# A graph network on one core: identity for a bias row, transposes a step ahead, sort digits first and four deep, own scores early

## The chip, the core and the metric

The kernel runs on one core of a Trainium2 chip. TensorE (PE) multiplies matrices out of SBUF into PSUM, VectorE (DVE) and ScalarE (ACT) do elementwise work, GpSimd (POOL) issues the gathers and scatters by index, and SyncE (SP) issues the regular DMAs in program order. Each engine runs its own instruction stream; semaphores order them. The metric is the device time of one execution, in microseconds (us); lower is better.

## The reference

Fifty thousand nodes of 128 features pass through four graph layers, each added to its input and normalized. There are 25000 edges, sorted by destination, so that the edges of one destination are neighbours in the list.

```python
edge_index = jnp.stack([src, dst])
x = _layernorm(x + _L0_gnn_ref(x, edge_index, edge_type_8, ...))   # relational: one matrix per edge type
x = _layernorm(x + _L1_gnn_ref(x, edge_index, ...))                # two mean-aggregating layers
x = _layernorm(x + _L2_gnn_ref(x, src, dst, edge_weight))          # three weighted sparse sums
x = _layernorm(x + _L3_gnn_ref(x, edge_index, ...))                # three attention layers
# one attention layer, self loops added to the edges:
h = (x @ W).reshape(N, H, C)                       # H, C = 4, 32; in the third layer 1, 128
e = leaky_relu(al_s[src] + al_d[dst], 0.2)         # al_s, al_d: h times a_src, a_dst, per head
p = jnp.exp(e - segment_max(e, dst)[dst])
alpha = p / (segment_sum(p, dst)[dst] + 1e-16)
out = segment_sum(h[src] * alpha[:, :, None], dst) + b
```

All of it is float32.

## The kernel before

**Layout.** Edge number p * 196 + t stands on partition p in tile t: 196 tiles (EPP) of 128 edges, whose runs of equal destination go along a partition. Sums by destination are therefore running scans over tiles on VectorE (acc = acc * same + x), with a carry between partitions at the end. A destination's row is kept at the slot of its last edge. Four tiles are a step (TS = 4); there are 50 steps. All other nodes are handled in node passes, in steps of 1024 rows. `pipelined` (L49) writes every engine's stream: for each base step it emits the listed parts with their offsets, so (product, -1) means that this engine does the product of the step before; steps in the middle are a hardware loop over two steps at a time, with a loop jump per two steps.

**Sort (L613 to L866).** An edge's position among the edges of equal or smaller source is wanted. A key is split into a low and a high digit. First a counting loop (`tiles`, L664): per tile VectorE marks both digits as one-hot rows (`hot`, L804, into olo and ohi) and PE multiplies them into a table of counts (psH, L719). VectorE marks tile t only when tile t-2 has been counted, since two of the four buffers are used. Then a loop over pairs of tiles (`pairs`): PE transposes the low digits (psR), spreads keys (psQ), counts the pair (psRun, L746) and looks up the running counts (psL, L753); VectorE adds the pair's counts to the running counts (run, L843), compares keys within the pair (twin, L847, L848), marks the next pair's digits (L829, L830), reduces the comparison, picks the looked-up place (L858) and adds it up (L835). Beside this POOL enters and gathers the numbers of rows, 400 indirect DMAs, and SP clears tables.

**Attention layers (loop over k_ = 0, 1, 2 from L2012).** Each round has three blocks, and all engines meet between blocks. The first gathers the source rows xrow of all 196 tiles on POOL, and beside it runs a node pass: in k_ = 0 the products for nodes without edges, in k_ = 1 and 2 a part of the final normalization (26 and 24 steps; tiles with "fin" in their names: two normalizations a step on VectorE and ScalarE, loads and stores by SP). The second (tiles "r_w_") is a serial chain on VectorE: it spreads each destination's own scores over its edges (both, spread, L2293 to L2300, with a small product psX for runs that cross partitions), forms edge logits e and own logits es, four penalties pen, running maxima forth and back, and exponentials. The third is the slot pass (tiles "r_s_"), for k_ = 0 and 1: per step VectorE weighs the gathered rows, scans them into acc, forms the divisor den, the mean and the node's own part z (L2728); PE transposes mean and z into one bank psT by adding two products with the identity (L2636, L2637), ScalarE rectifies psT into xT (L2657), PE multiplies xT with the next layer's weights into psG (L2645), ScalarE copies psG to tout (L2661), VectorE copies the new scores out of tout (ownal, L2733). In k_ = 1 the third layer's bias goes into psG by a product of one row of ones with one row of b2row (L2644). SP issues, in this order per step, keep(s+1) (the scanned sums to GS, L2599), load(s+2) (the own rows, L2593) and store(s) (tout to the next table, L2603). A scan that enters a half of acc waits until the sums kept from it have landed. In k_ = 2 another block ends the program.

The orders of the third block before the change:

```python
pipelined(sp, [(keep, 1), (load, 2), (store, 0)])
pipelined(pe, [(carry, 1), (product, 0)])      # product: transposes, then xT times weights
pipelined(act, [(product, 0)])                 # rectify into xT, then copy out of psG
```

## Time and profile before

| what | value |
|---|---|
| median of 3 runs | 6718.01 us (6711.86 to 6722.97) |
| the profiled execution | 6724.06 us, span of its records 6722.6 us |
| TensorE, matmuls | 4236.2 us busy |
| VectorE | 4670.8 us busy |
| ScalarE | 3415.1 us busy |
| GpSimd | 3542.9 us busy |
| DMA | 1008.74 MB, mean 150 GB/s |
| mean granted TensorE clock | 0.751 of full speed |

A busy share is a mean over many stages with different bounds, so a stage is read by itself: its stretch of time, what its engines wait for there, and the granted clock. "issue" as a releaser is time in which the profile shows nothing to wait for. Where a timeline merges instructions, the number behind x is their count and the duration spans them all.

### The profile page before, as it was taken

The numbers are of one execution on the slowest core, as the hardware profiler recorded it, in microseconds if no ns is written. First come the engines' busy times: TensorE is split into PE (matmuls) and PEld (weight loads), VectorE is DVE, ScalarE is ACT, GpSimd is POOL, SyncE is SP. The second block draws the span as 40 slices with busy tenths as digits, with TensorE's granted clock in tenths as the row PEclk, the third lists the DMA queues.
The fourth block names the chain that finished last, engine by engine and source line by source line (L and its number), as shares of the span: only waits on it lengthen the run. The fifth ranks groups of instructions, "written<-read, shape, count | busy, mean of one in ns | idle before, by whom it ended". The sixth has DMA issues, their size and how long they took to land. (4 is left out here: it accounts for less than half of the span.)

```text
span 6722.6 us, 95015 instructions
## 1 busy us (share of the span) xinstructions
PE 4236.2 (63%) x20282; PEld 3060.3 (46%) x20282; DVE 4670.8 (69%) x15444; ACT 3415.1 (51%) x8351; POOL 3542.9 (53%) x3386
## 2 busy tenths in 40 slices
PE   5877888888589966655353441666967108991075
PEld 2344566666456644443232221556966106770021
DVE  7788688888877856656565664886467784337786
ACT  0122477777768855545554443775422551115565
POOL 4774466666467767766666774002710660006555
PEclk9999999999889976665555555888989555555566
DMA  6100132333255643435576665998955542225443
GB/s 229 32 0 0 51 97 94 98 100 100 84 171 195 201 134 118 124 112 163 147 164 153 190 193 172 334 337 300 332 197 184 189 161 77 84 81 184 149 152 118
DMA packets 434808, 1008.74 MB, mean 150 GB/s; under 512 B 107516, under 2 KB 112639, under 8 KB 434620
## 3 DMA queue, kind: packets, MB, share of 16 engines
q1 hardware_dynamic: 322100, 853.19, 36.4%
q0 software_dynamic: 107712, 151.92, 10.5%
q10 hardware_dynamic: 4808, 1.72, 0.1%
q14 instruction: 142, 1.16, 0.1%
q8 instruction: 46, 0.75, 0.0%
HBM read 519.97 MB, written 493.43 MB: 151 GB/s over the span
## 5 line engine op out<-in xcount | busy, mean ns | idle before, releaser
L541 POOL DMA_INDIRECT xrow<-T,gidx x588 | 617.0, 1049 | 734.3 <-POOLq L1913 504.4
L541 POOL DMA_INDIRECT r_X<-E,gidxb x392 | 411.4, 1049 | 161.9 <-issue 109.5
L1749 PE MATMUL r_psO<-bias_L_gnn_b_l,ones 1*128 1x512 f32 x200 | 207.1, 1137 | 421.7 <-ACT r_z L1787 421.7
L541 POOL DMA_INDIRECT r_s_cap<-GS,leadslot x2 | 2.0, 1000 | 840.6 <-DMA GS<-r_s_acc 840.6
L1002 PEld LDWEIGHTS psM<-wrel,eT 128*128 128x128 f32 x3136 | 389.2, 199 | 47.2 <-issue 47.2
L1002 PE MATMUL psM<-wrel,eT 128*128 128x128 f32 x3136 | 399.0, 283 | 0.0
L1448 PE MATMUL r_psO<-bias_L_gnn_b_l,ones 1*128 1x512 f32 x400 | 277.4, 779 | 188.8 <-ACT r_xT L1477 188.8
L989 PE MATMUL psX<-mask,X 128*128 128x512 f32 x784 | 370.8, 596 | 7.9 <-DMA X<-in_x_dram,srcidx 6.7
L2272 PE MATMUL r_w_psX<-ownal,mside 128*128 128x4 f32 (+1 forms) x12 | 3.0, 352 | 570.3 <-PEq L2152 566.3
L541 POOL DMA_INDIRECT X<-in_x_dram,srcidx x196 | 207.4, 1058 | 263.6 <-PE psX L989 218.3
L1452 PE MATMUL r_psO<-wsage,r_xT 128*128 128x128 f32 x1600 | 331.4, 327 | 0.0
L1829 DVE SCALAR_TENSOR_TENSOR r_acc<-r_acc,sameb,r_X 128x128 f32<-128x128 f32 x588 | 207.4, 353 | 176.9 <-ACT r_X L1765 123.4
L1452 PEld LDWEIGHTS r_psO<-wsage,r_xT 128*128 128x128 f32 x1600 | 277.8, 236 | 81.1 <-issue 81.1
L541 POOL DMA_INDIRECT own<-in_x_dram,ownidx x200 | 264.3, 1321 | 68.2 <-issue 60.0
L1471 ACT ACTIVATE r_X<-r_X,rdeg 128x128 f32<-128x128 f32 x392 | 147.7, 424 | 289.2 <-DMA r_X<-H,gidx 224.9
L504 ACT ACTIVATE sd<-var,epsc 128x12 f32<-128x12 f32 (+2 forms) x425 | 122.8, 299 | 334.5 <-DVE var L522 234.8
L545 POOL DMA_INDIRECT out_dram<-r_t_res,outidx x197 | 194.5, 987 | 169.2 <-ACT r_t_res L2471 115.8
L541 POOL DMA_INDIRECT r_X<-X2S,dslotb x196 | 207.0, 1056 | 112.7 <-issue 50.3
L2272 PEld LDWEIGHTS r_w_psX<-ownal,mside 128*128 128x128 f32 x12 | 2.8, 323 | 571.0 <-issue 571.0
L541 POOL DMA_INDIRECT r_X<-H,gidx x196 | 212.5, 1084 | 90.4 <-issue 79.4
L509 ACT ACTIVATE n_res<-n_z,nmr,rstd 128x128 f32<-128x128 f32 x600 | 236.2, 479 | 39.4 <-DVE nmr L498 39.4
L2636 PE MATMUL r_s_psT<-ident,r_s_mean 128*128 128x128 f32 x800 | 212.0, 359 | 68.8 <-DVE r_s_z L2728 68.8
(453 smaller groups left out, 15071.6 us busy)
## 6 DMA issues: line engine op xcount, KB each, us to landing
T<-r_lin_out SPq DMA_DIRECT2D x100, 544.0 KB
AS<-r_acc SPq DMA_DIRECT2D x147, 256.0 KB, 3.3
T<-n_tout SPq DMA_DIRECT2D x50, 544.0 KB, 3.8
r_lin_nodes<-T SPq DMA_DIRECT2D x50, 544.0 KB, 6.0
r_s_own<-T SPq DMA_DIRECT2D x100, 272.0 KB, 2.8
T<-r_s_tout SPq DMA_DIRECT2D x100, 272.0 KB, 2.1
r_fin_nodes<-T SPq DMA_DIRECT2D x50, 544.0 KB, 3.7
GS<-r_s_acc SPq DMA_DIRECT2D x98, 264.0 KB, 2.3
```

Source lines behind the costliest of these rows:

```text
L504: nc.scalar.activation(sd[:, k, t0:t1], var[:, k, t0:t1], ACT.Sqrt, bias=epsc[:, 0:1], scale=factor * factor).then_inc(s_std, 1)
L509: m = nc.scalar.activation(dst[:, j, :], src[:, j, :], ACT.Identity, bias=nmr[:, k, j:j + 1], scale=rstd[:, k, j:j + 1])
L541: pool.indirect_dma_start(out=dst, out_offset=None, in_=table, in_offset=bass.IndirectOffsetOnAxis(ap=index, axis=0), bounds_check=last, o ...
L545: pool.indirect_dma_start(out=table, out_offset=bass.IndirectOffsetOnAxis(ap=index, axis=0), in_=rows_, in_offset=None, bounds_check=last, ...
L989: m = t.matmul(psX[:, half * 512:(half + 1) * 512], X[:, s.par * TS + k, :], mask[:, k % 2, half * 512:(half + 1) * 512], start=True, stop ...
L1002: m = t.matmul(psM[k % 2][:, 0:P], eT[:, k % 2, r * P:(r + 1) * P], wrel[:, r, :], start=r == 0, stop=r == R - 1)
L1448: t.matmul(ps[:, :, :], ones[0:1, :], biases[f"L1_gnn_b_l{k_}"][0:1, :, :], start=True, stop=False)
L1452: m = t.matmul(ps[:, j, :], xT[:, q, j * P:(j + 1) * P], wsage[:, 2 * k_ + 1, :], start=False, stop=j == TS - 1)
L1471: sc.activation(X[:, s.par * TS + k, :], X[:, s.par * TS + k, :], ACT.Copy, scale=rdeg[:, bass.ds(s.n * TS + k, 1)]).then_inc(s_wtd, 1)
L1749: t.matmul(psO[i % 2][q][:, :, :], ones[0:1, :], biases["L1_gnn_b_l1"][0:1, :, :], start=True, stop=False)
L1829: v.scalar_tensor_tensor(acc[:, n % DEEP, :], acc[:, (n - 1) % DEEP, :], sameb[:, n:n + 1], X[:, n % DEEP, :], ALU.mult, ALU.add).then_inc ...
L2636: t.matmul(psT[:, j * P:(j + 1) * P], mean[s.par][:, j, :], ident[:, :], start=True, stop=False)
```

## The change

Five edits, all in the order of instructions or in the operands; what is computed stays the same.

1. The counting loop uses all four buffers: tile t is marked when tile t-4 has been counted, and the loop body holds four tiles.
2. In the position loop VectorE marks the next pair's digits first and adds to the running counts after the comparison.
3. For k_ = 1 and 2 the spreading of own scores and the own logits move from the serial block to VectorE's start in the node pass, ahead of its first step; spread and logits are kept between the blocks, and scratch space is laid over the node pass's z. The four penalties are formed first in the serial block, without a wait behind each.
4. In the slot pass PE does the transposes of step s and then the product of step s-1; psT and xT have two buffers; ScalarE rectifies step s and copies step s-1 out; VectorE copies the scores of step s-2. SP's order is unchanged.
5. The bias product of k_ = 1 multiplies the 128 x 128 identity with all 128 rows of b2row, which hold the bias each, instead of one row of ones with one row.

```diff
-                for t in range(2):
+                for t in range(4):
                     part_(t, t)
-                with eng.Fori(1, EPP // 2 - 1) as i:
-                    part_(i * 2, 0)
-                    part_(i * 2 + 1, 1)
...
+                with eng.Fori(1, EPP // 4 - 1) as i:
+                    for k in range(4):
+                        part_(i * 4 + k, k)
...
-                            dve.wait_ge(s_hist, t - 1)
+                            dve.wait_ge(s_hist, t - 3)
...
+        def cross_own(psX, s_xo, HH):
+            for l in range(2):
+                m = nc.tensor.matmul(psX[:, l * HH:(l + 1) * HH], mside[:, :], score(ownal, SIDE, l, HH), start=True, stop=True)
+            m.then_inc(s_xo, 1)
+
+        def spread_own(dve, ch, s_xo, psX, both, spreadb, es, HH):
...
+            for l in range(2):
+                bl = slice(l * HH, (l + 1) * HH)
+                ch.link(v.tensor_tensor(both[:, :, bl], score(ownal, A, l, HH), col(mainend[:, A], HH), ALU.mult))
+                ch.link(v.tensor_tensor(spreadb[:, :, bl], col(sidend[:, A], HH), score(ownal, slice(SIDE, SIDE + 1), l, HH).to_broadcast([P, EPP, HH]), ALU.mult))
+            ch.link(v.tensor_tensor(both[:, :, :], both[:, :, :], spreadb[:, :, :], ALU.add))
+            dve.wait_ge(s_xo, 1)
...
+            for q in range(2 * HH):
+                at = ch.mark(v.tensor_tensor_scan(spreadb[:, ::-1, q], goes[:, ::-1], both[:, ::-1, q], 0.0, ALU.mult, ALU.add))
...
+                    zz = sb(pre + "fin_z", [P, 2 * TN * D], fp32, c)
...
+                    both = zz[:, 0:EPP * 2 * HH].rearrange("p (t q) -> p t q", t=EPP)
...
+                            spread_own(dve, Chain(dve, s_sp, 0), s_xo, psX, both, spreadb, es, HH)
...
+                        if k_ == 0:
+                            spread_own(dve, ch, s_xo, psX, both, spreadb, es, HH)
+                        for i, m in enumerate((same, goes, lead, trail)):
+                            ch.mark(v.tensor_scalar(pen[:, i, :], m[:, 0:EPP], 1.0, BIG, ALU.subtract, ALU.mult))
...
-                        def product(s):
-                            wait(pe, s_ev, s.n)
+                        def transposes(s):
+                            wait(pe, s_ev, free(s, 1))
...
+                        def product(s):
                             pe.wait_ge(s_ev, s.n + 1)
...
-                                    t.matmul(ps, ones[0:1, :], b2row[0:1, :], start=True, stop=False)
-                                m = t.matmul(ps, xT[:, j * P:(j + 1) * P], wgat[:, k_ + 1, :], start=k_ == 0, stop=True)
+                                    t.matmul(ps, ident[:, :], b2row[:, :], start=True, stop=False)
+                                m = t.matmul(ps, xT[s.par][:, j * P:(j + 1) * P], wgat[:, k_ + 1, :], start=k_ == 0, stop=True)
...
-                        pipelined(pe, [(carry, 1), (product, 0)])
+                        pipelined(pe, [(carry, 1), (transposes, 0), (product, -1)])
...
-                        pipelined(act, [(product, 0)])
+                        pipelined(act, [(rectified, 0), (taken_out, -1)])
...
-                                        (scan(3), 1), (weigh, 2), (own_scores, -1)])
+                                        (scan(3), 1), (weigh, 2), (own_scores, -2)])
```

VectorE in the sort's position loop, one pair, before (run: the running counts; twin: comparison within the pair; olo, ohi: the next pair's digits; part: its reduced comparison):

```order
L843 TENSOR_TENSOR run<-run,psRun 128x392
L847 SCALAR_TENSOR_TENSOR twin<-psQ,key,more_s 128x128
L848 SCALAR_TENSOR_TENSOR twin<-psQ,key,earlier 128x256
L829 TENSOR_SCALAR olo<-columns,lo 128x128
L830 TENSOR_SCALAR ohi<-columns,hi 128x392
L829 TENSOR_SCALAR olo<-columns,lo 128x128
L830 TENSOR_SCALAR ohi<-columns,hi 128x392
L854 TENSOR_REDUCE part<-twin 128x1
```

The same pair in the changed kernel, up to the same instruction:

```order
L829 TENSOR_SCALAR olo<-columns,lo 128x128
L830 TENSOR_SCALAR ohi<-columns,hi 128x392
L829 TENSOR_SCALAR olo<-columns,lo 128x128
L830 TENSOR_SCALAR ohi<-columns,hi 128x392
L843 SCALAR_TENSOR_TENSOR twin<-psQ,key,more_s 128x128
L844 SCALAR_TENSOR_TENSOR twin<-psQ,key,earlier 128x256
L850 TENSOR_TENSOR run<-run,psRun 128x392
L854 TENSOR_REDUCE part<-twin 128x1
```

The digits moved from behind the comparison to the head, the running counts from the head to behind the comparison.

ScalarE at the start of a slot pass, before (xT: rectified transposes; tout: copy of the product):

```order
L2657 ACTIVATE r_s_xT<-r_s_psT,gatbias 128x512
L2661 COPY r_s_tout<-r_s_psG 128x544
L2657 ACTIVATE r_s_xT<-r_s_psT,gatbias 128x512
L2661 COPY r_s_tout<-r_s_psG 128x544
L2657 ACTIVATE r_s_xT<-r_s_psT,gatbias 128x512
```

And in the changed kernel:

```order
L2687 ACTIVATE r_s_xT<-r_s_psT,gatbias 128x512 x2
L2693 COPY r_s_tout<-r_s_psG 128x544
L2687 ACTIVATE r_s_xT<-r_s_psT,gatbias 128x512
L2693 COPY r_s_tout<-r_s_psG 128x544
L2687 ACTIVATE r_s_xT<-r_s_psT,gatbias 128x512
```

A second rectification now stands ahead of the first copy, so each copy comes one step later; PE's products follow the same shift.

VectorE at the start of the changed kernel's node pass in k_ = 1 (r_fin_z here is the scratch space; own_spread and own_logits are what the serial block reads later):

```order
L2263 COPY r_fin_psR<-row_L_gnn_beta 128x128
L2033 TENSOR_TENSOR r_fin_z<-ownal,mainend 128x196x4
L2034 TENSOR_TENSOR r_own_spread<-sidend,ownal 128x196x4
L2033 TENSOR_TENSOR r_fin_z<-ownal,mainend 128x196x4
L2034 TENSOR_TENSOR r_own_spread<-sidend,ownal 128x196x4
L2035 TENSOR_TENSOR r_fin_z<-r_fin_z,r_own_spread 128x1568
L2037 SCALAR_TENSOR_TENSOR r_fin_z<-r_fin_psX,goes,r_fin_z 128x8
L2040 SCALAR_TENSOR_TENSOR r_own_spread<-goes,r_fin_z 128x196 x8
L2042 TENSOR_TENSOR r_own_logits<-r_own_spread 128x784
L2043 SCALAR_TENSOR_TENSOR r_own_logits<-r_own_logits 128x784
L527 BN_STATS st<-r_fin_nodes 128x6 x8
```

Before, L527 followed the copy into r_fin_psR directly, and the nine kinds of instruction between stood at the head of the serial block.

## Rows read from the trace of the kernel before

**Rows 1.** The page: busy time, share and instructions of each engine.
```profile
PE 4236.2 (63%) x20282; PEld 3060.3 (46%) x20282; DVE 4670.8 (69%) x15444; ACT 3415.1 (51%) x8351; POOL 3542.9 (53%) x3386
```

**Rows 2.** Busy time by stretch: counting, positions, slot pass one, slot pass two.
```profile
core 0: us, PE busy (x) PEld busy (x) DVE busy (x) ACT busy (x) POOL busy (x), PEclk, DMA share, GB/s
70.00:250.00 180.00, 162.10 (x392) 61.25 (x392) 129.94 (x389) 0.00 (x0) 137.04 (x137) 1.00 0.61 223
260.00:718.00 458.00, 336.78 (x1342) 197.56 (x1341) 373.43 (x1341) 101.62 (x286) 254.78 (x254) 1.00 0.01 0
5060.00:5220.00 160.00, 114.17 (x849) 104.59 (x850) 125.43 (x390) 45.95 (x71) 0.00 (x0) 0.97 0.55 182
5573.00:6063.00 490.00, 448.40 (x1567) 353.49 (x1566) 171.51 (x520) 63.01 (x97) 1.00 (x1) 0.52 0.24 81
```

**Rows 3.** The counting product's tile: its instructions and who waited (us, times).
```profile
L719 PE MATMUL psH<-ohi,olo x392: 492/493/1020, 69.7 to 250.0; 128*128 128x392 f32 x196
...
  DVE olo L809: 46.3, 99
```

**Rows 4.** Instructions in order of time (start, us, engine), counting's start; a pair's products.
```profile
69.06 0.29 DVE L809 TENSOR_SCALAR olo<-columns,lo 128x128 f32<-128x128 f32 x1
69.60 0.28 DVE L809 TENSOR_SCALAR olo<-columns,lo 128x128 f32<-128x128 f32 x1
...
407.28 1.48 PE L746 MATMUL psRun<-ohi,olo 128*128 128x392 f32 x4
408.60 1.48 PE L753 MATMUL psL<-run,oloT 128*128 128x392 f32 x4
```

**Rows 5.** The running counts' tile: VectorE's sum and who waited.
```profile
L843 DVE TENSOR_TENSOR run<-run,psRun x97: 561/564/565, 259.9 to 719.1; 128x392 f32<-128x392 f32 x97
...
  DVE run L843: 89.6, 97
```

**Rows 6.** In order of time, the sort block's end on POOL and VectorE.
```profile
595.88 1.00 POOL L541 DMA_INDIRECT gidx<-row_of_node,srcidx  x1 [0.30 <-issue]
...
725.59 0.26 DVE L866 CAST placei<-place 128x196 int32<-128x196 f32 x1
```

**Rows 7.** In order of time, slot pass one's ring; its keeps and their landing.
```profile
5195.91 0.69 DVE L2728 TENSOR_TENSOR r_s_z<-r_s_own,r_s_share 128x512 f32<-128x512 f32 x1
5196.75 0.46 PE L2636 MATMUL r_s_psT<-ident,r_s_mean 128*128 128x128 f32 x2 [1.02 <-DVE r_s_z L2728]
...
5197.77 0.36 DVE L2688 SCALAR_TENSOR_TENSOR r_s_acc<-r_s_acc,same,xrow 128x132 f32<-128x132 f32 x1
...
5198.39 0.39 PE L2637 MATMUL r_s_psT<-ident,r_s_z 128*128 128x128 f32 x2
...
5199.53 0.68 DVE L2728 TENSOR_TENSOR r_s_z<-r_s_own,r_s_share 128x512 f32<-128x512 f32 x1
5199.62 1.19 PE L2645 MATMUL r_s_psG<-wgat,r_s_xT 128*128 128x136 f32 x8 [0.85 <-ACT r_s_xT L2657]
...
5201.00 0.61 ACT L2661 COPY r_s_tout<-r_s_psG 128x544 f32<-128x544 f32 x1 [1.51 <-PE r_s_psG L2645]
...
5201.80 0.33 SPq L2603 DMA_DIRECT2D T<-r_s_tout  x1
...
5202.38 0.33 SPq L2599 DMA_DIRECT2D GS<-r_s_acc  x1
...
L2599 SPq DMA_DIRECT2D GS<-r_s_acc x49: 332/332/441, 5003.0 to 5220.2; - x49
...
GS<-r_s_acc SPq DMA_DIRECT2D x29, 264.0 KB, 2.1
```

**Rows 8.** Who waited for whom (us, times, longest), slot pass one, then two.
```profile
DVE ownal L2733 <- ACT r_s_tout L2661: 25.0, 25, 3.4
DVE r_s_den L2707 <- issue: 9.2, 21, 0.5
...
DVE ownal L2733 <- ACT r_s_tout L2661: 278.1, 48, 9.4
```

**Rows 9.** In order of time, slot pass two's product; its keeps.
```profile
5860.08 0.82 PE L2644 MATMUL r_s_psG<-b2row,ones 1*128 1x136 f32 x2 [0.78 <-ACT r_s_xT L2657]
...
5864.58 0.50 PEld L2644 LDWEIGHTS r_s_psG<-b2row,ones 1*128 1x128 f32 x2 [0.25 <-issue]
...
5865.94 0.64 PE L2636 MATMUL r_s_psT<-ident,r_s_mean 128*128 128x128 f32 x2
5866.37 0.64 PE L2637 MATMUL r_s_psT<-ident,r_s_z 128*128 128x128 f32 x2
...
L2599 SPq DMA_DIRECT2D GS<-r_s_acc x49: 332/332/432, 5564.9 to 6037.7; - x49
```

**Rows 10.** Gathers beside node pass one; its end and the serial stretch.
```profile
L541 POOL DMA_INDIRECT xrow<-T,gidx x196 | 211.4, 1079 | 77.9 <-issue 59.4 <-PEq L2152 18.4
...
5501.74 7.20 SPq L2182 DMA_DIRECT2D out_dram<-r_fin_out  x2
...
5512.42 1.00 POOL L541 DMA_INDIRECT xrow<-T,gidx  x1 [0.30 <-issue]
...
5523.14 0.97 DVE L2293 TENSOR_TENSOR r_w_both<-ownal,mainend 128x784 f32<-128x784 f32 x1 [17.83 <-PEq L2152]
...
5533.07 0.98 DVE L2303 TENSOR_TENSOR r_w_e<-xrow,r_w_spread 128x784 f32<-128x784 f32 x1
...
5535.09 0.98 DVE L2305 TENSOR_TENSOR r_w_es<-r_w_spread 128x784 f32<-128x784 f32 x1
...
5537.11 0.26 DVE L2309 TENSOR_SCALAR r_w_pen<-same 128x196 f32<-128x196 f32 x1
...
out_dram<-r_fin_out SPq DMA_DIRECT2D x3, 512.0 KB, 2.7
```

**Rows 11.** The same end and stretch after node pass two.
```profile
6342.09 1.01 POOL L541 DMA_INDIRECT xrow<-T,gidx  x1 [0.30 <-issue]
...
6352.81 0.51 DVE L2293 TENSOR_TENSOR r_w_both<-ownal,mainend 128x196 f32<-128x196 f32 x1 [34.84 <-PEq L2152]
...
6356.61 0.51 DVE L2303 TENSOR_TENSOR r_w_e<-xrow,r_w_spread 128x196 f32<-128x196 f32 x1
...
6357.54 0.36 DVE L2305 TENSOR_TENSOR r_w_es<-r_w_spread 128x196 f32<-128x196 f32 x1
...
6358.34 0.26 DVE L2309 TENSOR_SCALAR r_w_pen<-same 128x196 f32<-128x196 f32 x1
```

More of the change, by code:

```diff
@@ L838, in position @@
                         if not ends(m):
[L839 to L843 removed]
+                            mark_digits(m + 1, 1 - par)
                         dve.wait_ge(s_row, m + 1)
@@ L849, in position @@
                         if not ends(m):
-                            mark_digits(m + 1, 1 - par)
+                            dve.wait_ge(s_run, m + 1)
+                            if not (isinstance(m, int) and m == 0):
+                                dve.wait_ge(s_look, m * 2)
+                            dve.wait_ge(s_cp, m + 1)
+                            v.tensor_tensor(run[:, 1 - par, :], run[:, par, :], psRun[par][:, 0:KH], ALU.add).then_inc(s_cp, 1)
                         if not begins(m):
@@ L2263, in gnn_kernel @@
                 with nc.Block() as block:
[L2264 to L2266 removed]
                     @block.tensor
                     def _(pe):
[L2271 to L2273 removed]
+                        if k_ == 0:
+                            cross_own(psX, s_xo, HH)
                         pe.wait_ge(s_dg, 1)
```

81 lines of the change are left out of this document (38 added, 43 removed).

## The prediction

> **What bounds the kernel now.** I read the page's busy line first [rows 1]: no engine is busy for more than 69% of 6722.6 us, so the bound changes from stage to stage. The view of busy time by stretch comes next [rows 2], for the stages the diff touches. In the sort's counting TensorE is busy 162 of 180 us and VectorE 130, at full clock; in its position loop VectorE is busy 373 of 458 us. In the first slot pass (k_ = 0) PE is busy 114 of 160 us at a granted clock of 0.97; in the second (k_ = 1), the same code plus one bias product per tile, 448 of 490 us at 0.52, about the lower level of 1.2 GHz. There PE is the bound. The waits tell the rest. Counting: VectorE waits 46.3 us for PE [rows 3]. Positions: it waits 89.6 us at the running counts (L843) for a product issued just before [rows 5]. Slot passes: it waits at the copy of own scores (L2733) for the evacuated product, 25.0 us in the first, 278.1 us in the second [rows 8]. Between the node pass and the next slot pass lies a serial VectorE stretch that starts only when all gathers are in [rows 10].
>
> **Counting four deep.** Now 196 tiles from 69.7 to 250.0 us, 0.92 each [rows 3]. With two buffers the digits of tile t wait for the count of t-2; with four, for t-4, so the slower engine decides. VectorE's unhindered distance is 69.06 to 69.60, 0.54 [rows 4]; I add 0.11 for a loop jump per four tiles (9.2 us over 21 jumps where VectorE opens a loop body, 0.44 each [rows 8]) and 0.05 for POOL's disturbance: 0.70. PE's distance is 0.66 (psRun to psL, the same two shapes twice, 1.32 us [rows 4]). Gain 0.22 x 196 = 43 us; bounds 0.66 (51) and 0.80 (24).
>
> **Digits first in the position loop.** Per pair: (719.1 - 259.9)/96 = 4.78 us, of which 0.92 is the wait for psRun (89.6/97) [rows 5]. In the new order two digit pairs and two twins, some 1.8 us of work, stand ahead of the running counts, and PE can start the next pair's transposes one pair earlier, so psRun is long done. The next bound is VectorE's own work: 4.78 - 0.92 = 3.86, plus 0.22 for the jump, which the wait hid until now (0.44 per two pairs), plus 0.05 because the digits now wait for the picks right ahead of them: 4.13. Gain 0.65 x 96 = 63 us; bounds 0.4 (38; more stalls at the loop's head) and 0.9 (86; none). PE has 337/458 of 4.78 = 3.5 us per pair, below. Together 106 us. A floor stands under it: POOL issues its last gather of this block at 595.9, while the block ends at 725.6 [rows 6], so at most about 126 us can go.
>
> **Transposes a step ahead, first slot pass.** PE's order becomes transposes(s), product(s-1); the own-score copy is a step later, so the 25.0 us wait over 49 steps (0.51 of a step) goes. The keeps go out from 5003.0 to 5220.2, 4.52 us apart, 4.55 if the first two, 3.2 apart, are left out [rows 7], so VectorE alone would need 4.04. But product(s-1) now comes behind transposes(s), and SP, whose order is untouched, issues store(s) ahead of keep(s+2). The own rows' load follows too. I follow that ring from the own part z(k-1) (L2728): z at 5195.91 to PE's start 5196.75, 0.84; the transposes to 5198.39 and one more pair at its 0.22: 1.86; product start 5199.62 to its copy 5201.00: 1.38; copy to SP's store 5201.80: 0.80; store to keep 5202.38: 0.58; keep to landing 2.1 [rows 7]. The scan of step k+2 reuses the buffer and waits for that landing; it stands 1.76 ahead of z(k+1) (5197.77 to 5199.53). Sum 9.32 us for two steps, against 9.10 now; in every second step the SP loop adds some 0.1 to 0.3. So 4.67 to 4.75 per step where VectorE alone would do 4.04: the wait moves from the own scores to the kept sums. I take 4.67: +0.12 x 49 = +6, and +4 for one more step of lag at the end: +10 us. Bounds: -25 (ring harmless) and +25 (the three transfers landing 0.5 later twice a ring).
>
> **Bias by identity, second slot pass.** The keeps go out from 5564.9 to 6037.7, a step is 9.85 us, 10.0 by the same correction [rows 9]; the bias and product take 5865.94 - 5860.08 = 5.86 of it, 16 passes of 0.37, with 0.25 us of idle ahead of most loads of weights [rows 9]. The first pass's transposes, which are two products per tile into one bank just as the new bias and product are, take 0.22 for two passes at full clock [rows 7], 0.43 at half (5865.94 to 5866.37) [rows 9]. So the product becomes 16 passes like these: 1.84 us at full clock, 3.45 at half. The clock: the only thing by which the PE work of the two passes differs is the one-row bias product; without it 0.97 was granted at 71% busy, with it 0.52 at 92% [rows 2]. I take full clock. PE then needs 1.86 + 1.84 = 3.7 per step, and the ring decides: 9.32 + 0.92 (eight more passes) = 10.24 for two steps, with the loop's share 10.4: 5.2 a step. Gain (10.0 - 5.2) x 49 = 235, less 4 for the lag: 231 us. Bounds: 292 (VectorE's 4.04) and 152 (half clock, 3.45 + 3.45 = 6.9 per step).
>
> The rows thus show that clock and busy share part ways here: the busier stretch got the lower clock. The Trainium skill (TensorE: Matmul & The Clock Gate, Part 1) says that the clock is set by how busy PE has been recently; by busy share alone the second pass would have had the full clock already, and the edit would buy no clock. The same page (LDWEIGHTS) says that the load goes by columns and not by the contraction's rows, so a one-row bias would cost what the identity does. By both rules together almost nothing of the 231 us is left; the rows of the second pass disagree with both.
>
> **Own scores early.** In k_ = 1 the stretch 5523.14 to 5533.07 (9.9 us) and the logits 5535.09 to 5537.11 (2.0) move ahead of the node pass, and the four penalties lose their links (0.3): 12.2 us off the serial stretch [rows 10]. In k_ = 2: 6352.81 to 6356.61 and 6357.54 to 6358.34, with the links 4.9 us [rows 11]. The cover: VectorE first idles 3.3 us there for its load anyway; the rest, up to 8.6 us, pushes the node pass back. Its last store, issued 7.2 us after 5501.74 at the latest [rows 10], would go out by 5517.5. The stage ends by POOL: the last gather starts at 5512.42, the next stage at 5523.14 [rows 10]; in k_ = 2, 6342.09 and 6352.81, the same 10.7 us. A store takes 2.7 us to land [rows 10], so it still hides, by about 2 us in k_ = 1. Gathers cost 1000 ns at best and 1079 on average beside this VectorE work [rows 10]; seven more such instructions may hold them up by 3 us (1 in k_ = 2). Gains 9 and 4; bounds 12 and 0 together with 17 at the best. If the cover were gone in k_ = 1, all 8.6 us would come back.
>
> **Sum.** -43 - 63 + 10 - 231 - 9 - 4 = -340 us. The profiled execution took 6724.06 us (span 6722.6), 6 above the median of the runs, 6718.01; from the median: 6378 us.
>
> **Rivals.**
> A, the ring through SP does not bind (transfers land sooner when spread out): 4.04 per step in both passes, -25 and -292: 6718 - 106 - 25 - 292 - 13 = 6282. For it: the landing is a median and may shorten; against it: every term of the ring is in rows. 12%.
> B, the clock stays low in the second pass although the product streams better: 6.9 per step, gain 152 instead of 231: 6457. For it: the transposes there, full-row work, ran low too [rows 9]. 8%.
> C, the bias costs what it did and the clock stays low, as the two rules of the page would have it: a step is 3.44 + 5.86 = 9.3, gain 0.7 x 49 = 34: 6718 - 106 + 10 - 34 - 13 = 6575. 3%.
> D, slower than before: the store at the head of SP's queue holds keep and load so long that both slot passes stretch. That needs the 330 us of the other terms back, 3.4 us a step over 98 steps, a ring of about 17 us; even at half clock the terms above give 9.32 + 1.6 + 2.5 = 13.4. 1%.
> E, the sort gives less (60 us: loop heads stall VectorE in both loops): 6423. 14%.
> My forecast has the rest, 62%.
>
> The range 6300 to 6470 holds the forecast, B and E, and leaves out most of A, C and D. This kernel's measurement can tell about 0.2%, 13 us. Faster by more than that 98%; within it 1%; slower 1%.
>
> **What would show it.** Counting 0.70 us a tile, VectorE no longer waiting for PE; positions 4.13 a pair, no wait at the running counts, the block's end near 620 with POOL still done at 597. In the second slot pass a clock near 0.97 and steps near 5.2; in both passes VectorE waiting at the first scan of a step for the kept sums' DMA and no more at the own scores; if those waits are missing and steps are near 4, A is right. A clock near 0.5 there proves B or C, told apart by 0.43 or 0.75 us for two passes. The stretch before slot pass two shrinks by 12 us and its gathers stretch by 3. A total above 6470 proves me wrong on the clock.

## The result and the profile after

The changed kernel took 6497.1 us (median of 4 runs, 6466.1 to 6537.0), the kernel before beside it 6720.5: a ratio of 0.967, with a 95% interval of 0.961 to 0.972. That is faster by 223 us. Predicted were 6378 us and a range of 6300 to 6470: right in sign, too good by 119 us in size, and outside the range.

The profiled execution took 6492.91 us, span 6491.4, so 231.2 less than the span before. Its busy line and the granted clock in 40 slices:

```profile
PE 4038.6 (62%) x20282; PEld 2994.6 (46%) x20282; DVE 4650.7 (72%) x15444; ACT 3418.1 (53%) x8351; POOL 3545.9 (55%) x3386
...
PEclk8999999999689966655555555888997755775566
```

Only TensorE's busy time has changed much, from 4236 to 4039 us [rows 1]; no engine is busy for more than 72%, so it is again a matter of stages. A slice is 162 us, so the first slot pass is in slices 30 and 31 (counted from 0; both 7) and the second in slices 34 and 35 (both 7): neither has the full clock. I look at them by stretch, beside the two loops of the sort (columns: stretch, us, then busy us of each engine, the granted clock, the DMA share, GB/s):

```profile
core 0: us, PE busy (x) PEld busy (x) DVE busy (x) ACT busy (x) POOL busy (x), PEclk, DMA share, GB/s
70.00:200.00 130.00, 130.00 (x388) 74.57 (x387) 120.10 (x388) 0.00 (x0) 99.82 (x100) 0.98 0.83 308
215.00:590.00 375.00, 344.02 (x1330) 187.88 (x1328) 362.66 (x1324) 100.61 (x283) 284.37 (x280) 1.00 0.02 1
4940.00:5140.00 200.00, 128.90 (x802) 125.96 (x801) 118.26 (x367) 43.79 (x68) 0.00 (x0) 0.79 0.42 141
5560.00:5780.00 220.00, 168.70 (x1037) 165.94 (x1036) 114.03 (x352) 41.60 (x64) 0.00 (x0) 0.75 0.36 120
```

The counting now has TensorE busy for all of its 130 us. The second slot pass has a clock of 0.75 and not 0.52 [rows 2]. But the first has fallen from 0.97 [rows 2] to 0.79, with TensorE busy 64% of the time: something makes it stand still. The waits of VectorE and TensorE in the first pass, and in the second (columns: who waits, for what, us in total, times, longest):

```profile
PE r_s_psT L2664 <- DVE r_s_z L2760: 94.9, 25, 4.5
DVE r_s_acc L2720 <- DMA GS<-r_s_acc: 66.6, 23, 3.6
DVE ownal L2765 <- ACT r_s_tout L2693: 31.7, 20, 2.1
```
```profile
PE r_s_psT L2664 <- DVE r_s_z L2760: 69.8, 22, 3.2
DVE ownal L2765 <- ACT r_s_tout L2693: 65.2, 22, 3.6
DVE r_s_acc L2720 <- DMA GS<-r_s_acc: 62.7, 23, 2.8
```

The wait for the kept sums (GS), which no row of before has, is there: once in two steps in both passes, 66.6/23 = 2.9 and 62.7/23 = 2.7 us each. But the wait for the own scores, which I had said would go, is there too: 31.7 us in the first pass (25.0 before [rows 8]) and 65.2 in the second. The transfers of kept sums themselves (L2627) give the pace (columns: count, duration, first and last start), first pass and second:

```profile
L2627 SPq DMA_DIRECT2D GS<-r_s_acc x49: 332/332/433, 4888.0 to 5169.5; - x49
```
```profile
L2627 SPq DMA_DIRECT2D GS<-r_s_acc x49: 332/332/678, 5503.2 to 5820.0; - x49
```

That is 281.5/48 = 5.86 us a step in the first pass, where before had 4.53 [rows 7] and I had said 4.67; and 316.8/48 = 6.60 in the second, where before had 9.85 [rows 9] and I had said 5.2.

Where the 231.2 us are, by the starts of the stages' first instructions on VectorE in both traces (the end of the sort by the first row gather behind it):

| stretch | before, us | after, us | difference | predicted |
|---|---|---|---|---|
| sort | to 727.5 | to 608.3 | -119.2 | -106 |
| stages between (only the first serial block changed, by 0.7 us) | 4272.2 | 4276.5 | +4.2 | 0 |
| first slot pass | 242.2 | 304.9 | +62.7 | +10 |
| node pass, k_ = 1 | 281.2 | 284.2 | +3.0 | +3 |
| serial stretch, k_ = 1 | 38.5 | 26.1 | -12.4 | -12 |
| second slot pass | 512.5 | 343.6 | -168.9 | -231 |
| node pass and serial stretch, k_ = 2 | 293.6 | 291.7 | -1.9 | -4 |
| last block, code unchanged | 354.9 | 356.2 | +1.2 | 0 |

Two rows hold the error: 53 and 62 us too good, both slot passes. The path that closes on itself here (a step's kept sums leave, land, free the buffer for the scan two steps on, and the work behind that scan delays the next kept sums) I call the ring, and once around it, two steps, a turn. One turn of the ring in the first pass (columns: start, duration, engine, line, operation; in brackets how long the engine had been idle and what released it):

```profile
5050.41 0.33 SPq L2627 DMA_DIRECT2D GS<-r_s_acc  x1
...
5053.19 0.36 DVE L2720 SCALAR_TENSOR_TENSOR r_s_acc<-r_s_acc,same,xrow 128x132 f32<-128x132 f32 x1 [2.90 <-DMA GS<-r_s_acc]
...
5054.95 0.68 DVE L2760 TENSOR_TENSOR r_s_z<-r_s_own,r_s_share 128x512 f32<-128x512 f32 x1
...
5055.78 0.77 PE L2664 MATMUL r_s_psT<-ident,r_s_mean 128*128 128x128 f32 x2 [4.19 <-DVE r_s_z L2760]
...
5056.34 0.63 PE L2665 MATMUL r_s_psT<-ident,r_s_z 128*128 128x128 f32 x2
...
5058.90 0.44 PE L2665 MATMUL r_s_psT<-ident,r_s_z 128*128 128x128 f32 x2
...
5059.17 1.09 PE L2675 MATMUL r_s_psG<-wgat,r_s_xT 128*128 128x136 f32 x8
...
5060.44 0.61 ACT L2693 COPY r_s_tout<-r_s_psG 128x544 f32<-128x544 f32 x1 [0.37 <-PE r_s_psG L2675]
...
5061.23 0.33 SPq L2631 DMA_DIRECT2D T<-r_s_tout  x1
...
5061.82 0.33 SPq L2627 DMA_DIRECT2D GS<-r_s_acc  x1
```

The landing of the kept sums in this pass:

```profile
DMA to landing us min/median/max: 2.1/2.3/3.2
```

Read the turn from top to bottom. The sums leave at 5050.41; the scan that reuses their buffer resumes at 5053.19, 2.78 later, of which the landing takes 2.3, so the scan starts some 0.5 us behind it. The own part z stands 1.76 behind it; 0.83 later TensorE starts to transpose, having been idle for 4.19 us. And it does so at 0.43 to 0.44 us a pair (5056.34 to 5058.90 are six), half its pace, until 5058.90; the product starts at 5059.17. These transposes took 3.39 us and not 1.86. Then product to copy 1.27, copy to store 0.79, store to the next kept sums 0.59. The turn of two steps is 11.41 us where I had summed 9.32.

### The profile page after: what moved, and what is told of

Same layout as the page of the kernel before. It is cut to its first block and busy times, and to the rows that moved or that the text cites. A ratio compares the mean times of both kernels' runs of the same rounds, so it can differ in the third digit from the quotient of the medians.

```text
span 6491.4 us, 94755 instructions
## 1 busy us (share of the span) xinstructions
PE 4038.6 (62%) x20282; PEld 2994.6 (46%) x20282; DVE 4650.7 (72%) x15444; ACT 3418.1 (53%) x8351; POOL 3545.9 (55%) x3386
## 5 line engine op out<-in xcount | busy, mean ns | idle before, releaser
L1749 PE MATMUL r_psO<-bias_L_gnn_b_l,ones 1*128 1x512 f32 x200 | 207.1, 1136 | 421.2 <-ACT r_z L1787 421.2
L1448 PE MATMUL r_psO<-bias_L_gnn_b_l,ones 1*128 1x512 f32 x400 | 279.7, 785 | 184.3 <-ACT r_xT L1477 184.1
L2687 ACT ACTIVATE r_s_xT<-r_s_psT,gatbias 128x512 f32<-128x512 f32 x100 | 68.7, 687 | 401.5 <-PE r_s_psT L2665 401.5
L2664 PEld LDWEIGHTS r_s_psT<-ident,r_s_mean 128*128 128x128 f32 x800 | 166.2, 257 | 233.2 <-issue 233.2
```

The costliest lines, as they stand in the source:

```text
L1448: t.matmul(ps[:, :, :], ones[0:1, :], biases[f"L1_gnn_b_l{k_}"][0:1, :, :], start=True, stop=False)
L1749: t.matmul(psO[i % 2][q][:, :, :], ones[0:1, :], biases["L1_gnn_b_l1"][0:1, :, :], start=True, stop=False)
L2664: t.matmul(psT[s.par][:, j * P:(j + 1) * P], mean[s.par][:, j, :], ident[:, :], start=True, stop=False)
L2687: sc.activation(xT[s.par][:, :], psT[s.par][:, :], ACT.Relu, bias=gatbias[:, k_:k_ + 1]).then_inc(s_ev, 1)
```

## The experiments

The kernel before was run beside each group of kernels (medians 6726.9, 6728.7 and 6741.0 us in the three groups, 6720.5 beside the changed kernel). So ratios compare best, medians of different groups only to some 20 us, and passes by their kept sums best of all.

**The store a step later.** My theory: SyncE's queue, in which the store of step s stands ahead of the kept sums of step s+2, closes a ring; the ring makes TensorE idle; and the idle gaps cost it the clock, which lengthens the ring. The rivals: the lag alone keeps the clock down, or a landing that takes too long. The edit:

```diff
-                        pipelined(sp, [(keep, 1), (load, 2), (store, 0)])
+                        pipelined(sp, [(keep, 1), (load, 2), (store, -1)])
```

> The changed kernel, with the store of a slot pass's finished rows issued by SyncE one step later, so that it no longer stands ahead of the transfer of the sums (GS) in the queue. Theory A (the order in SyncE's queue closes the ring of scan, product, store and kept sums, and the gaps that it leaves in TensorE bring the clock down): VectorE stops waiting for GS, both slot passes go at VectorE's pace, 4.0 to 4.6 us a step, the granted clock in them returns to 0.95 or more, and the median is 6260 to 6330 us. Theory B (the lag itself, with its gaps in TensorE, keeps the clock down whatever the queue does): clock 0.75 to 0.8 and 5.2 to 6.5 us a step, 6430 to 6500 us. Theory C (the landing of the kept sums takes too long by itself): the waits for GS stay, about 6490 us.

Measured: 6279.6 us (6266.1 to 6292.9), ratio 0.933 to the kernel before, 0.931 to 0.935. Kept sums of both passes, and the stretches:

```profile
L2627 SPq DMA_DIRECT2D GS<-r_s_acc x49: 332/332/432, 4905.8 to 5088.5; - x49
```
```profile
L2627 SPq DMA_DIRECT2D GS<-r_s_acc x49: 332/332/432, 5420.8 to 5625.8; - x49
```
```profile
4940.00:5060.00 120.00, 92.06 (x751) 86.72 (x750) 109.10 (x342) 40.27 (x62) 0.00 (x0) 1.00 0.64 214
5460.00:5600.00 140.00, 122.16 (x1043) 119.41 (x1042) 115.65 (x356) 42.20 (x66) 0.00 (x0) 1.00 0.57 191
```

Steps of 182.7/48 = 3.81 and 205.0/48 = 4.27 us at full clock, VectorE busy 91% in the first. No wait of VectorE for GS is left in either pass. All that VectorE waits for in the first, from 4920 to 5085, is a result of its own:

```profile
DVE r_s_acc L2720 <- DVE r_s_den L2739: 9.1, 21, 0.4
```

Theory A; the first pass is even under the range I gave it. With the store moved the lag is worth having, and this kernel is the fastest of all, 447 us under the kernel before beside it and 217 under the changed kernel's median.

**Is the low clock a cause or only a sign?** Fill TensorE's gaps with work nobody needs, and leave the queue as it is:

```diff
+                psF = pb(cpre + "psF", [P, P], c)
...
+                        def filler(s):
+                            for _ in range(8):
+                                t.matmul(psF[:, :], ident[:, :], ident[:, :], start=True, stop=True)
+
-                        pipelined(pe, [(carry, 1), (transposes, 0), (product, -1)])
+                        pipelined(pe, [(carry, 1), (transposes, 0), (product, -1), (filler, -1)])
```

> The changed kernel, with eight more matmuls of the identity by itself (128 columns, into a PSUM tile that nobody reads) after each step's product in both slot passes, where TensorE stands idle 3 to 4 us for the next turn of the ring. Theory A (these gaps bring the granted clock down, and the lower clock lengthens the ring): the clock in the passes rises to 0.95 or more, the transposes that start a turn take 1.9 us and not 3.4, the ring of two steps goes from 11.4 to 9.9 us in pass one and from 13.7 to 10.8 in pass two, 240 and 260 us between the first and last kept sums, and the median is 6380 to 6420 us although TensorE does more. Theory B (the clock has another cause, and more work on TensorE is only more work): 8 matmuls of 0.45 us stand in each step, the passes grow by 40 to 90 us each, median 6560 to 6650 us.

Measured: 6384.6 us (6383.2 to 6388.7), 113 us less than the changed kernel (by the ratios to the kernel before beside each, 0.949 and 0.967, 122) although TensorE does 800 products more. The stretches, and the transposes that start a turn:

```profile
4940.00:5140.00 200.00, 182.23 (x1554) 178.38 (x1553) 127.75 (x407) 50.60 (x78) 1.00 (x1) 0.98 0.46 156
5520.00:5700.00 180.00, 180.00 (x1588) 179.92 (x1587) 114.88 (x366) 43.11 (x67) 0.00 (x0) 1.00 0.45 152
```
```profile
5050.31 0.33 SPq L2628 DMA_DIRECT2D GS<-r_s_acc  x1
...
5051.28 0.46 PE L2665 MATMUL r_s_psT<-ident,r_s_mean 128*128 128x128 f32 x2 [0.73 <-DVE r_s_z L2765]
...
5052.91 0.39 PE L2666 MATMUL r_s_psT<-ident,r_s_z 128*128 128x128 f32 x2
...
5053.08 0.36 DVE L2725 SCALAR_TENSOR_TENSOR r_s_acc<-r_s_acc,same,xrow 128x132 f32<-128x132 f32 x1 [0.91 <-DMA GS<-r_s_acc]
5053.14 1.09 PE L2676 MATMUL r_s_psG<-wgat,r_s_xT 128*128 128x136 f32 x8
```

Clock 0.98 and 1.00 instead of 0.79 and 0.75; the transposes, from 5051.28 to the product at 5053.14, take 1.86 us. The kept sums run from 4879.9 to 5118.9 and from 5454.6 to 5718.2: 4.98 and 5.49 us a step. The ring is still closed (VectorE waits 51.7 us for GS from 4940 to 5140, and 49.2 in the changed kernel), but each turn has its full-clock length: 9.96 and 10.98 us for two steps. So the low clock was a cause: worth 0.88 us a step in the first pass and 1.11 in the second, 96 us between first and last kept sums. Theory A; what the median gained beyond these 96 us lies outside the two stretches.

The clock records of the traces agree. In the two slot passes of the changed kernel the clock fell 43 times, each time within or right behind an idle time of TensorE of over 2 us; with the gaps filled it did not fall once between first and last kept sums.

By the Trainium skill (TensorE: Matmul & The Clock Gate, HAM oscillation — how this bites in real kernels) waits between short bursts of matmuls bring TensorE back to the low clock at each wait, so each burst starts cold. The trace agrees: six transposes after a gap of 4.19 us at 0.43 us a pair, with the gap filled 0.22 to 0.23 behind a first one of 0.29.

**The parts of the slot pass, one by one.** Identity alone on the kernel before:

```diff
-                                    t.matmul(ps, ones[0:1, :], b2row[0:1, :], start=True, stop=False)
+                                    t.matmul(ps, ident[:, :], b2row[:, :], start=True, stop=False)
```

> The kernel before with the identity bias alone. Theory A (the one-row matmuls hold slot pass two's clock at 0.52 and cost 0.37 us a pair more): slot pass two goes nearly as pass one of the kernel before, 4.5 to 5.2 us a step at a clock over 0.9, 512 us become 225 to 260, the median is 6430 to 6470 us. Theory B (only the columns streamed count, the clock stays at 0.52): four matmuls of 0.75 us become 0.45, the pass shortens by some 50 to 100 us, median 6620 to 6670 us.

Measured: 6475.4 us (6467.6 to 6490.6), ratio 0.962 (0.960 to 0.964). This one line brings 250 us, as much as the whole change (whose ratio beside its own before is 0.967, 0.961 to 0.972). In the second pass:

```profile
5600.00:5800.00 200.00, 164.81 (x1317) 153.82 (x1316) 148.62 (x450) 53.27 (x82) 0.00 (x0) 1.00 0.51 170
```

Full clock at 82% busy, where the one-row bias had 0.52 at 92% [rows 2]; the kept sums run from 5581.9 to 5816.2, 4.88 us a step, so the pass is 238 us shorter. Theory A (the median lies 5 us above its range). The one-row product cost both its own time and the clock; the rows of the next run show the two apart.

The changed kernel with the one-row bias put back:

```diff
-                                    t.matmul(ps, ident[:, :], b2row[:, :], start=True, stop=False)
+                                    t.matmul(ps, ones[0:1, :], b2row[0:1, :], start=True, stop=False)
```

> The changed kernel with the one-row bias put back. Theory A (the ring through the queue sets pass two, the product is one part of it): each ring of two steps grows from 13.7 by 1.2 to 4 us, 7.4 to 8.9 us a step, clock 0.6 to 0.75, median 6530 to 6610 us. Theory B (one-row matmuls bring the clock to 0.52 as in the kernel before): 9.3 us a step, 455 us in the pass, median 6600 to 6640 us. Theory C (the bias makes nothing once the transposes go ahead): 6490 us.

Measured: 6528.7 us (6520.3 to 6547.1). The medians of this and of the changed kernel lie 32 us apart, the second passes by their kept sums (5487.2 to 5852.4, 7.61 us a step) 48 us, at a clock of

```profile
5520.00:5840.00 320.00, 314.93 (x1334) 254.52 (x1333) 150.74 (x459) 54.56 (x84) 0.00 (x0) 0.67 0.32 109
```

So with the ring closed the identity is worth 1.0 us a step, without the lag 5.0 (9.85 less 4.88). Theory A in the steps and the clock; the median lies 1 us below its range. Theory B's clock of 0.52 did not come back, so the one-row bias alone does not fix the clock at that level: the order of the products around it has a share.

Two products of this kernel, two of the changed kernel, all at the low clock, and all that TensorE waited for others in this kernel's stretch:

```profile
5651.20 0.82 PE L2675 MATMUL r_s_psG<-wgat,r_s_xT 128*128 128x136 f32 x2
5651.96 0.82 PE L2674 MATMUL r_s_psG<-b2row,ones 1*128 1x136 f32 x2
```
```profile
5653.80 0.66 PE L2674 MATMUL r_s_psG<-b2row,ident 128*128 128x136 f32 x2
5654.26 0.66 PE L2675 MATMUL r_s_psG<-wgat,r_s_xT 128*128 128x136 f32 x2
```
```profile
PE r_s_psT L2664 <- DVE r_s_z L2760: 5.0, 18, 1.0
```

The one-row product and the full one beside it start 0.75 us apart, with the identity 0.45. At the full clock, in the same two traces, it is 0.43 (5642.66 to 5643.09) and 0.23 (5658.69 to 5658.92). That is the bias's own time. The clock is the other part: in this kernel's second pass the clock records show 34 falls, every one while TensorE worked on the bias and weight products and none behind an idle time of more than 0.6 us, and 34 rises, every one among the transposes. So two things lowered the clock in these kernels: idle time in the ring, and the one-row products in a TensorE that hardly waited. Why the products do it is not shown.

The changed kernel without the lag, identity kept: the slot pass's TensorE, ScalarE and own-score order as before (one psT, one xT).

```diff
-                        pipelined(pe, [(carry, 1), (transposes, 0), (product, -1)])
+                        pipelined(pe, [(carry, 1), (product, 0)])
...
-                        pipelined(act, [(rectified, 0), (taken_out, -1)])
+                        pipelined(act, [(product, 0)])
```

> The changed kernel with the slot pass's transposes, copies and own scores back in their old order (no lag), identity bias kept. Theory A (the lag closes the ring): pass one is again 4.5 us a step at a clock near 0.97 (285 us of it become 220), pass two 4.5 to 5.2 us a step (344 become 225 to 260), median 6310 to 6350 us. Theory B (the lag is worth what it costs, and pass one was slow for a clock that another stage set): pass one stays over 5.5 us a step, pass two at 6 or more, median 6450 to 6520 us.

Measured: 6339.9 us (6328.3 to 6361.5), 157 us less than the changed kernel: theory A. Kept sums 4883.8 to 5103.5 (4.58 us a step) and 5438.6 to 5671.9 (4.86), at

```profile
4920.00:5090.00 170.00, 120.93 (x892) 110.54 (x890) 130.66 (x405) 48.64 (x75) 0.00 (x0) 0.96 0.54 180
5460.00:5660.00 200.00, 165.23 (x1317) 154.08 (x1318) 150.75 (x455) 53.28 (x82) 0.00 (x0) 1.00 0.51 170
```

The lag, with the queue as it was, made both passes longer: 62 us in the first and 84 in the second between first and last kept sums. Does the later store help by itself? The same kernel with the store a step later:

```diff
-                        pipelined(sp, [(keep, 1), (load, 2), (store, 0)])
+                        pipelined(sp, [(keep, 1), (load, 2), (store, -1)])
```

> The changed kernel without the lag, and with SyncE's store of a slot pass one step later. Theory A (the store's place in the queue matters only together with the lag, since without it nobody waits for the kept sums): as without the lag and the store in its old place, 4.5 to 4.6 us a step in pass one and 4.8 to 4.9 in pass two, 6325 to 6355 us; so the 60 us between that kernel and the one with lag and later store are the lag's. Theory B (the later store by itself frees a step): 3.8 and 4.3 us a step, about 6280 us.

Measured: 6327.1 us (6323.0 to 6329.9); kept sums 4875.9 to 5091.6 and 5422.9 to 5654.5, 4.49 and 4.83 us a step. Theory A, within 0.1 us a step. The lag and the later store bring much only together (the later store alone takes 6 us off the two passes):

| kernel | first pass, us a step | second pass | median |
|---|---|---|---|
| store in its old place, no lag | 4.58 | 4.86 | 6339.9 |
| store later, no lag | 4.49 | 4.83 | 6327.1 |
| store in its old place, lag (the changed kernel) | 5.86 | 6.60 | 6497.1 |
| the same, gaps filled | 4.98 | 5.49 | 6384.6 |
| store later, lag | 3.81 | 4.27 | 6279.6 |

**The sort.** Digits first alone on the kernel before (the running counts move behind the comparison, as in the changed kernel; two counting buffers stay):

```diff
                     def position(m, par):
                         if not ends(m):
+                            mark_digits(m + 1, 1 - par)
...
-                        if not ends(m):
-                            mark_digits(m + 1, 1 - par)
```

> The kernel before with the order of the position loop alone (digits first). Theory A (VectorE sets the loop at 3.97 us a pair as in the changed kernel): 97 pairs by 0.76 less, VectorE ends near 652 us instead of 725.6, still behind GpSimd's last row numbers (596), so all of it shows: median 6645 to 6665 us. Theory B (the order brings it only with the shorter counting ahead, or waits move to the end): less than 40 us.

Measured: 6654.0 us (6644.8 to 6667.8), ratio 0.989 (0.985 to 0.992). The running counts go from 254.3 to 635.0 us, 3.97 a pair, and VectorE's last conversion (placei, the sort's end on VectorE) starts at 639.7, 85.9 us sooner: 78 by the 96 distances of 0.82, the rest at the loop's two ends. The median moved by 75. Theory A in the pace and the median; VectorE's end came 12 us sooner than expected.

Count four deep alone on the kernel before (the loop body holds four tiles, as in the changed kernel; of the edit only the wait is shown):

```diff
-                        wait(dve, s_hist, t - 1)
+                        wait(dve, s_hist, t - 3)
```

> The kernel before with the count four buffers deep alone. Theory A (the round trip between VectorE and TensorE was the bound): counting goes at 0.67 us a tile, 49 us less, median 6670 to 6685 us. Theory B (part of the gain needs the other edits): under 40 us.

Measured: 6682.0 us (6652.9 to 6690.6), ratio 0.992 (0.990 to 0.995), 47 us less; VectorE's last conversion at 676.1, 49.5 sooner. Theory A. Together VectorE ends 128.5 us sooner in the changed kernel (below, 597.14 against 725.59 [rows 6]), 7 less than the two parts add up to. The rows of the changed kernel's sort: the count products, the running counts, and the end.

```profile
L719 PE MATMUL psH<-ohi,olo x392: 492/492/1022, 69.5 to 201.3; 128*128 128x392 f32 x196
...
  DVE olo L809: 2.6, 5
```
```profile
L850 DVE TENSOR_TENSOR run<-run,psRun x97: 544/552/564, 211.1 to 592.4; 128x392 f32<-128x392 f32 x97
...
  PE psRun L746: 1.9, 1
```
```profile
597.14 0.53 DVE L866 CAST placei<-place 128x196 int32<-128x196 f32 x1
597.91 1.01 POOL L541 DMA_INDIRECT gidx<-row_of_node,srcidx  x1 [0.30 <-issue]
...
607.13 0.99 POOL L942 IOTA place<- 128x1024 f32 x1 [8.21 <-POOLq L674]
...
608.28 1.24 POOL L541 DMA_INDIRECT X<-in_x_dram,srcidx  x1 [0.15 <-issue]
```

TensorE sets the counting (0.67 us a tile), VectorE the positions, with 1.9 us of waiting left of 89.6 [rows 5]. But the next stage starts 9 us behind the last gather on GpSimd (597.91), and GpSimd's own first instruction there waited 8.21 us for its own queue. Is the end now GpSimd's? VectorE gets 16 copies more ahead of its last conversion:

```diff
                     dve.wait_ge(s_pos, PAIRS)
+                    for _ in range(16):
+                        ch.link(v.tensor_copy(count[:, :], columns[:, :]))
```

> The changed kernel with 16 more copies of a 128x392 tile on VectorE at the sort's end, ahead of the last conversion (placei): some 7 to 9 us more on VectorE, chained. Theory A (the sort now ends by GpSimd, whose last row numbers are issued at 597.9 us and which is free only some 9 us later): VectorE's end moves from 597.7 to about 606, the next stage still starts at 607 to 608.5, and the median stays within 3 us of the changed kernel's. Theory B (VectorE's end still decides, plus a fixed way to the next stage): the next stage starts 7 to 9 us later.

Measured: 6487.8 us (6474.7 to 6522.5).

```profile
594.67 7.33 DVE L867 COPY count<-columns 128x392 f32<-128x392 f32 x16
...
602.04 0.26 DVE L868 CAST placei<-place 128x196 int32<-128x196 f32 x1
...
607.66 0.99 POOL L944 IOTA place<- 128x1024 f32 x1 [8.22 <-POOLq L674]
```

7.33 us of work more on VectorE, and the next stage starts 0.5 us from where it did. Theory A in the trace; the median lies 9 us under the changed kernel's and not within 3, which in a kernel whose runs spread over 71 us says nothing. With 48 copies:

```diff
-                    for _ in range(16):
+                    for _ in range(48):
```

> The changed kernel with 48 more copies on VectorE at the sort's end, chained (16 of them took 7.33 us, so 22.0 us). Theory A (the sort ends at the later of two ends: GpSimd's, near 607, and VectorE's with some 2 us behind it): VectorE ends near 617, the next stage starts at 618 to 620, 11 to 13 us later than with no copies. Theory B (a fixed way of 9 to 10 us lies behind whichever ends last): 626 to 628.

```profile
615.22 0.26 DVE L868 CAST placei<-place 128x196 int32<-128x196 f32 x1
...
615.97 0.99 POOL L944 IOTA place<- 128x1024 f32 x1 [16.95 <-POOLq L674]
```

This is a single run, of 6503.1 us, and only its trace is used. Now VectorE decides, and the next stage starts 0.75 us behind its conversion, 8.8 us later than with no copies. That is theory A in kind, but short of its 11 to 13 us: the copies ended 2 us sooner than I had reckoned, and I had left 2 us for the way to the next stage. So the sort ends at the later of two ends, VectorE's and one that lies 9.2 us behind the start of GpSimd's last gather (597.91 to 607.13). VectorE's end of 597.14 in the changed kernel is 9 us sooner than of any use.

**Own scores early alone** on the kernel before:

```diff
                             dve.wait_ge(s_rows, 2)
+                            spread_own(dve, Chain(dve, s_sp, 0), s_xo, psX, both, spreadb, es, HH)
```

> The kernel before with the own scores early alone. Theory A (the scans leave the serial stretch after the row gathers and hide beside them): in the second layer the stretch from the node pass's end to slot pass two shrinks by 12 us and the node pass grows by 3, in the third layer 5 us go; median 10 to 18 us under the kernel before. Theory B (the early scans only delay the node pass by what they take, 12 us): no difference, within 5 us.

Measured: 6720.3 us (6705.7 to 6738.1) beside 6741.0, ratio 0.998 (0.9958 to 0.9999): 14 us by the ratio, at the edge of what can be told, so I rest on the trace. There the serial stretch of k_ = 1 goes from 5528.00 to 5553.75, 25.8 us instead of 38.5, and that of k_ = 2 is 5.1 us shorter; the node pass of k_ = 1 takes 285.7 us instead of 281.2, 4.5 more and not 3. Together that is 13 us, which fits the ratio. Theory A; that it reached the median in full is not shown.

## Why the prediction failed where it did

Point by point, by its own steps:

- **Counting four deep**: right in kind, -49 instead of -43. The term mis-sized was the distance, 0.67 and not 0.70: TensorE decided and not VectorE (2.6 us of waiting), so neither the loop jump nor the disturbance I had added to VectorE counted.
- **Digits first**: the wait went as said (89.6 to 1.9 us). The distance is 3.97 and not 4.13: alone the edit brought 86 us where I had taken 63. Of these 78 came by the distance and 8 at the loop's ends, for which I had no term; that the total equals my outer bound is chance. I had charged the loop jump (0.22) and a new wait (0.05) in full, and 0.11 of these 0.27 came.
- **The floor under the sort**: wrong by its size. I had set it at GpSimd's last issue, "at most about 126 us"; what counts lies 9.2 us behind. I had read that very distance, 10.7 us from the last gather to the next stage, for the node passes [rows 10], and not applied it here. The two errors nearly cancelled: -119 against -106.
- **Transposes a step ahead, the step that failed**: the ring was the right one, from z over TensorE, ScalarE's copy, the store, the kept sums to the scan, and VectorE waits for the kept sums as I said (but for the own scores as well, 31.7 us, which I had said it would not). Two terms of its sum were wrong. From kept sums to scan I counted 2.1 us, the landing alone; it took 2.78, as the landing was 2.3 and some 0.5 us lie behind it. And the transposes stood in it at their full-clock price of 1.86, because before had a clock of 0.97 there [rows 2]. But in before TensorE is not made to wait for a transfer once in two steps. In the ring it is, for 4.19 us in the turn shown, and it came out of that at half clock: 3.39. With both mended the sum is 9.32 + 0.68 + 1.53 = 11.5, and the turn shows 11.41, the other terms being 0.12 shorter; without the clock it is 10.0, which is what the filled gaps gave (9.96).
- **Bias by identity**: the claim on which most of the gain hung, that the one-row bias had kept the clock at 0.52, is shown by the identity alone: 1.00. (That nothing else had a share is not: with the lag the same bias had 0.67.) What failed is again that I carried "full clock" into a pass that the ring makes wait: 10.24 for two steps became 13.2. The same terms make it up. In the turn from 5644.96 to 5658.62 it is 2.71 us from kept sums to scan (0.61 more), 3.54 for the transposes (1.68 more) and 3.43 from product to copy (1.13 more, as the first five of its eight products run at the low clock): 10.24 + 3.42 = 13.66, which is the turn, and the mean over the pass is 13.2. With the gaps filled it is 10.98 against 10.24 + 0.61 = 10.85. The price was on record: rival D puts the ring at half clock at 13.4. What the forecast lacked was that the ring would bring the clock down. My rival B had the clock low with the products streaming, 6.9 us a step; the measured 6.60 is nearest to it, but its reason (the clock stays as it was) is not the cause: the clock was freed by one edit and lost again by another.
- **Own scores early**: -12.4 in the serial stretch and +3.0 in the node pass, as said; in k_ = 2 -5.1 as said, but +3.2 and not +1 in the node pass, so -2 and not -4.
- **Rival A**, 4.04 us a step and 6282 us, is met in its numbers by the store one step later: 3.81 and 4.27, 6280 us. Its reason is not: the kept sums do not land sooner (2.2 and 2.1 us in the two passes of that kernel, where I had counted 2.1); the wait went because the store had left its place.

The Trainium skill (TensorE: Matmul & The Clock Gate, LDWEIGHTS) has the load's time go by columns and not by the rows of the contraction. For the load the trace agrees: in the second pass of before the one-row load took 0.50 us for two passes [rows 9], and so did the full load beside it. What does not follow is what I drew from it, that the one-row bias costs what the identity does: the products start 0.75 us apart and not 0.45. When I wrote that the rows disagree with both rules, I had read them against my own inference and not against the load's time.

One thing stays open. The runs of the changed kernel spread over 71 us (6466 to 6537), those of the kernel with the store later over 27 and of the one with filled gaps over 6. The ring is hardly the reason: in the three traces with this slot pass (the changed kernel, and those with 16 and 48 copies) it takes 281.5, 285.0 and 285.8 us between first and last kept sums in the first pass and 316.8, 314.2 and 321.9 in the second, while the stages between the sort and the first slot pass take 4276.5, 4309.4 and 4270.3. What moves those stages is not known.

## What to carry to other kernels

A sum along a ring must be made at the clock that the ring itself leaves. If the turn makes TensorE wait for a transfer, as here for 3 to 4 us, make the sum at the low level as well, for the transposes here 3.4 us and not 1.9, whatever clock the stage had before. When work is put off by a step on some engines, look at the queue that carries both its result and an earlier step's input, and put its entry off as well: the same lag cost 145 us between kept sums with the store in its old place and gained 60 with it moved. And where a stage's clock is low although TensorE hardly waits, a bias product of one row is worth replacing by a full one before anything else is touched: here one line gave 250 us. The earlier layers have such products too (L1448 and L1749 of before), but no run replaces them, and in the stretch of L1749 the clock is low with TensorE busy for only 44%, so there other reasons may hold.

## What the runs showed of the hardware

- Eight products of 128 columns more per step, in TensorE's gaps, made the kernel 113 us faster: clock 0.79 to 0.98 and 0.75 to 1.00.
- A one-row product between full ones: clock 0.52 at 92% busy; a full identity in its place: 1.00 at 82% busy, with the rest of the kernel untouched. Starts lie 0.75 us apart with the one-row product and 0.45 with the identity at the low clock, 0.43 and 0.23 at the full one.
- From the start of GpSimd's last indirect gather to its first instruction in the next stage pass 9.2 us (597.91 to 607.13), with the gather's own record ending after 1.01. Five other traces of the same sort give 9.2 as well, the one with 16 copies 9.3. At the end of the node pass 10.7 us to VectorE's first instruction. An engine that ended within that time cost nothing: 16 copies more on VectorE moved the next stage by 0.5 us.
- From the landing of the kept sums to the scan that it releases on VectorE: some 0.5 us (2.78 less 2.3).
